# Two attention stages: low maxima kept on chip, V loaded by batch, and another order of the banded stage's work

## The chip, the cores and the metric

The kernel runs on one core of one Trainium2 chip. The metric is device time in microseconds (us) of one execution, taken as the median of the runs shown.

## What is computed

The input x has 4 sequences of 2048 tokens with 256 channels. Four residual blocks follow one another, each on a layer norm of x: banded attention (16 heads of 16 channels, each token sees 32 tokens to either side), a linear layer with scaled integer weights, causal attention with sines and cosines added to queries and keys, and the same linear layer again.

```
x = x + banded_attention(layernorm(x)) @ w_proj + b_proj
x = x + (layernorm(x) @ CB.T) * (SCB / 127) + bias
x = x + causal_attention(layernorm(x)) @ Wo
x = x + (layernorm(x) @ CB.T) * (SCB / 127) + bias
```

## The kernel before

The program runs six phases one after the other, with a barrier between them: a setup, three token phases (which project to queries, keys and values, and apply the linear layers), and between these two attention phases, "window" (the banded one) and "causal", both written by `attention_phase`. The change touches only that function, the constants, and the scratch tensors that the program hands to it.

**Steps, groups, units.** An attention phase has 16 steps; a step is 4 heads of one sequence. Queries are cut into 4 groups of 512. A *unit* is a piece of a group's keys: in the banded stage a group is one unit (4 a step), in the causal stage a group has 4 to 16 units (40 a step). The work of one unit is called a *slot* here.

**What a unit does.** Exact scores need the maximum of each query's scores first. *Jobs* (L918 to 936, 8 a slot in the banded stage) compute scores with queries on the partitions into one of three banks of a ring (`M_RING`), and VectorE reduces each bank to maxima (`part`, L1016, L1025, L1029). When a group is done, VectorE reduces `part` to `top` (L1036), and POOL negates it and splits it into three bf16 parts (L1059 to 1067). TensorE *turns* the 48 columns of parts in one matmul with the identity (L950) into a bank of the same ring; ScalarE copies the 48 x 128 result to `low` (L981). SP stores `low` to a scratch tensor in device memory (L829) and, one slot later in its program, fetches it (L794) as three rows of `QA`, rows 96 to 98, for all four heads. The same rows of `KA` are ones (L989, L990, L1048), so that the matmul of the *scores* (L880, L885), with keys on the partitions, subtracts the maximum: a contraction over 99 rows. ScalarE takes the exponential of two heads at a time (L964), and the *values* (L909, L914) multiply the probabilities with V, which has a column of ones for the sums. ScalarE copies the result (L974) and SP stores it (L847, L849).

**Order.** `order` is TensorE's program, written slot by slot (L753 to 767). In slot n stand, in this order: the scores of two heads of unit n - LEAD, half of the jobs of unit n, the scores of the other two heads, the rest of the jobs but two, the values of unit n - LEAD - 1, the last two jobs, and the turn of the group whose jobs ended one slot before (banded) or two (causal). `LEAD` (L662) is the number of slots by which the maxima run ahead of the scores: 4 in the banded stage, 20 in the causal one. The jobs, turns and banks are matched by semaphores: a use of a bank waits for the reader of the use three before.

**SP's queue.** SP issues every transfer, in the order of its program: at slots 0 and 1 of a step (counted in the scores' units) the six transfers of Q and the six of K for two steps on (256 KB each, three buffers, L722), at slot 2 V for the next step (L731; in the banded stage two transfers of 544 KB, in rows of 272 bytes, since each row holds 4 heads of 17 numbers), in each slot with a turn the store of `low` and the fetch of the turn before, and every second slot the outputs.

Of the kernel before, what the change touches and what calls it, by code (L numbers as in the profile page):

```python
# [13 lines left out]
P = 128  # L14
# [20 lines left out]
ROWS = 6 * D  # L35
VW = D + 1
# [19 lines left out]
def constants():  # L56
# [22 lines left out]
    win_k = np.where(win_k, 0.0, NEG).astype(f)  # L79
    idx = np.arange(S, dtype=f)  # L80
# [9 lines left out]
            "pos_t": pos_t, "spread": np.ascontiguousarray(spread)}  # L90
# [529 lines left out]
def attention_phase(nc, con, w, scr, tag, windows, score_scale):  # L620
# [41 lines left out]
    LEAD = U if windows else U // 2  # L662
# [5 lines left out]
    with ExitStack() as ctx:  # L668
# [4 lines left out]
        V_LOADS = VT // NT  # L673
        OUTS = HG + 1
        V = m.sb("V", [P, BUFS, VT, HG, VW])
# [5 lines left out]
        neg = m.sb("neg", [P, HG, TG])  # L681
        rest = m.sb("rest", [P, HG, TG])
        top_parts = m.sb("top_parts", [P, 2, PARTS, HG, TG], BF16)
        low = m.sb("low", [PARTS * HG * TG, LOWS, P], BF16)
# [16 lines left out]
        ones_set = [m.sem(f"ones_set{k}") for k in range(BUFS)]  # L701
# [4 lines left out]
        v_in = [m.sem(f"v_in{k}") for k in range(BUFS)]  # L706
        low_kept = [m.sem(f"low_kept{i}") for i in range(LOWS)]
        low_in = [[m.sem(f"low_in{k}_{g}") for g in range(QG)] for k in range(BUFS)]
# [16 lines left out]
        def load_v(sp, step, buf, arrived):  # L725

            src = scr["v"].rearrange("s (t c) -> s t c", t=STEPS)[:, step]

            for i, first in enumerate((0, WQ) if windows else (PAD,)):
                dst = V[:, buf, i:VT:2] if windows else V[:, buf]  # L730
                sp.dma_start(dst.rearrange("p u j c -> p u (j c)"),  # L731
                             src[first:first + S].rearrange("(u p) c -> p u c", p=P)).then_inc(arrived, 16)


# [19 lines left out]
        for n, k, u in slots():  # L754
# [30 lines left out]
        with nc.Block() as block:  # L785
            @block.sync
            def _(sp):
                n_low = 0

                def fetch(n):  # L790

                    k, g = n // QG, n % QG
                    sp.wait_ge(low_kept[n % LOWS], 16 * (n // LOWS + 1))
                    sp.dma_start(QA[ROWS:ROWS + PARTS, k % BUFS, :, PAD + g * GW:PAD + (g + 1) * GW],  # L794
                                 scr["low"][n % (BUFS * QG)]).then_inc(low_in[k % BUFS][g], 16)

# [14 lines left out]
                load(sp, 0, 0, qk_in[0])  # L811
                sp.wait_ge(qk_in[0], 16 * ROW_LOADS)
                load(sp, 1, 1, qk_in[1])
                load_v(sp, 0, 0, v_in[0])
                for n, k, u in slots():

                    if u == 0 and 0 < k < STEPS:

                        sp.wait_ge(s_done, 2 * k * U)
                        if k >= 2:  # L820
                            sp.wait_ge(pv_done, (k - 1) * U)
                    if u < 2 and 0 <= k < STEPS - 2:
                        load(sp, k + 2, (k + 2) % BUFS, qk_in[(k + 2) % BUFS], operands=(u,))
                    if u == 2 and 0 <= k < STEPS - 1:
                        load_v(sp, k + 1, (k + 1) % BUFS, v_in[(k + 1) % BUFS])
# [31 lines left out]
            def _(pe):  # L857
                n_half = n_pv = 0

                def scores(k, u, half):  # L860
# [3 lines left out]
                    if half == 0 and u == last_unit.get(g - 1, -1) + 1:  # L864

                        pe.wait_ge(low_in[buf][g], 16 * arrivals(k))
                    if half == 0 and u == 0 and k < BUFS:
                        pe.wait_ge(mask_set, 1)
                        pe.wait_ge(ones_set[k], 1)
                    if n_half >= 2:  # L870
                        pe.wait_ge(exp_done, n_half - 1)
                    for i in range(2):
                        j = 2 * half + i
                        bank = s_bank[:, n_half % 2, i, :]
                        if windows:
                            v = 0 if g == 0 else 2 if g == QG - 1 else 1
                            pe.matmul(bank, w["ident_b"][:], mask_k[:, v, :], start=True, stop=False)
                            for n in range(GW // WQ):
                                q0 = g * GW + n * WQ
                                last = pe.matmul(bank[:, n * WQ:(n + 1) * WQ], KA[0:ROWS + PARTS, buf, j, q0:q0 + P],  # L880
                                                 QA[0:ROWS + PARTS, buf, j, PAD + q0:PAD + q0 + WQ],
                                                 start=False, stop=(n == GW // WQ - 1))
# [250 lines left out]
```

## Time and profile before

| what | value |
|---|---|
| median of three runs | 2878.63 us (2877.7 to 2879.22) |
| profiled execution, its own time | 2879.87 us |
| its span | 2878.1 us |
| banded stage in it (first transfer issued to the last) | 185.3 to 650.8 us |
| causal stage in it (first transfer issued to the last scores) | 992.3 to 2700 us |
| busy: TensorE, VectorE, ScalarE, POOL | 2599.3, 2138.8, 1701.8, 488.5 us |
| mean granted clock of TensorE | 0.954 |

The busy times are sums over six phases with different limits, so they say little about one of them; a stage is read from its own stretch. PE is TensorE's matmuls, PEld its weight loads (which run beside the matmuls), DVE is VectorE, ACT is ScalarE, SP is the queue that issues the transfers. A granted clock of 1.0 is 2.4 GHz, 0.5 is 1.2 GHz. In a row of waits or of a timeline, the name behind the arrow is what ended the wait. Matmuls are pipelined, so the durations of neighbours overlap, and the distance between two starts is what one costs.

### The profile page before, as it was taken

To read this page: it belongs to the slowest core of one execution; us is meant where nothing else is said; L and a number is where in the kernel's file an instruction comes from. 1 tells how busy PE (TensorE), PEld (TensorE's weight loads), DVE (VectorE), ACT (ScalarE), POOL (GpSimd) and SP (SyncE) were. 2 spreads that over 40 slices of the span, in tenths; PEclk is the share of its full clock that TensorE was granted. 3 is DMA by queue.
4 is the path that set the end of the run, shared out by engine and by line. 5 is a ranking of instruction groups with operands and counts; after the bars stand their busy time and mean duration, and the time that the engine had idled before them with its cause. 6 is when DMAs were issued, how large, how long until landed. Compare 5 with 4: busy or idle time off the path is not lost. (4 is left out here: it accounts for less than half of the span.)

```text
span 2878.1 us, 60829 instructions
## 1 busy us (share of the span) xinstructions
PE 2599.3 (90%) x22340; PEld 1356.0 (47%) x22404; DVE 2138.8 (74%) x6715; ACT 1701.8 (59%) x2375; POOL 488.5 (17%) x1075
## 2 busy tenths in 40 slices
PE   6957777776999699999999999999999999999688
PEld 5844555565998523333333333333333333333278
DVE  5657777764665498888888888888888888888056
ACT  6943444453666427667666667666666666666533
POOL 4641111114554400000000000000000000000043
PEclk9978899898999869999999999999999999999899
DMA  7778888867774650220221122022022022000384
GB/s 239 258 224 170 195 185 181 190 127 225 219 215 138 201 110 6 62 62 20 45 62 45 19 62 58 7 62 59 6 62 62 19 45 62 14 7 10 82 249 144
DMA packets 289473, 302.78 MB, mean 105 GB/s; under 512 B 133268, under 2 KB 243128, under 8 KB 289144
## 3 DMA queue, kind: packets, MB, share of 16 engines
q1 hardware_dynamic: 289176, 298.90, 41.0%
q8 instruction: 177, 2.90, 0.5%
q14 instruction: 120, 0.98, 0.1%
HBM read 193.16 MB, written 105.66 MB: 104 GB/s over the span
## 5 line engine op out<-in xcount | busy, mean ns | idle before, releaser
L964 ACT ACTIVATE causal_probs<-causal_s_bank 128x1024 f32<-128x1024 f32 (+3 forms) x1280 | 1087.0, 893 | 483.7 <-PE causal_s_bank L885 333.2
L1029 DVE TENSOR_REDUCE causal_part<-causal_m_bank 128x1 f32<-128x512 f32 x1536 | 972.5, 684 | 131.5 <-PE causal_m_bank L935 124.6
L935 PE MATMUL causal_m_bank<-causal_KA,causal_QA 96*128 96x512 bf16 (+3 forms) x2560 | 778.0, 357 | 33.6 <-DMA causal_KA<-k_parts 25.4
L885 PE MATMUL causal_s_bank<-causal_QA,causal_KA 99*128 99x512 bf16 (+3 forms) x2560 | 706.5, 348 | 4.3 <-DMA causal_QA<-low_maxima 2.2
L914 PE MATMUL causal_o_bank<-causal_probs,causal_V 128*17 128x512 f32 (+3 forms) x5120 | 591.9, 534 | 0.4 <-ACT causal_probs L964 0.4
L1025 DVE CUSTOM_DVE_ANT_0 causal_junk<-causal_m_bank,causal_mask_q 128x128 bf16<-128x128 f32 (+3 forms) x1024 | 445.9, 486 | 99.8 <-PE causal_m_bank L935 95.6
L935 PEld LDWEIGHTS causal_m_bank<-causal_KA,causal_QA 96*128 96x128 bf16 x2560 | 204.0, 97 | 666.7 <-DVE causal_part L1029 325.0
L1016 DVE CUSTOM_DVE_ANT_0 window_junk<-window_m_bank,window_mask_q 128x192 bf16<-128x192 f32 x1024 | 294.3, 352 | 110.6 <-PE window_m_bank L931 106.8
L885 PEld LDWEIGHTS causal_s_bank<-causal_QA,causal_KA 99*128 99x128 bf16 x2560 | 241.9, 98 | 189.7 <-ACT causal_probs L964 21.0
L1059 POOL TENSOR_SCALAR causal_neg<-causal_top 128x16 f32<-128x16 f32 x64 | 16.2, 253 | 1573.7 <-DVE causal_top L1036 1573.7
L964 ACT ACTIVATE window_probs<-window_s_bank 128x1024 f32<-128x1024 f32 x128 | 130.5, 1023 | 172.4 <-PE window_s_bank L880 172.4
L889 PE MATMUL causal_s_bank<-causal_mask_k,ident_b 128*128 128x128 bf16 x1024 | 204.0, 220 | 0.0
L880 PE MATMUL window_s_bank<-window_QA,window_KA 99*128 99x64 bf16 x2048 | 113.4, 202 | 89.3 <-DMA window_QA<-low_maxima 83.1
L931 PE MATMUL window_m_bank<-window_KA,window_QA 96*128 96x192 bf16 x1024 | 148.5, 270 | 42.0 <-DMA window_KA<-k_parts 28.0
L914 PEld LDWEIGHTS causal_o_bank<-causal_probs,causal_V 128*17 128x17 f32 x5120 | 84.8, 95 | 200.4 <-issue 182.2
L889 PEld LDWEIGHTS causal_s_bank<-causal_mask_k,ident_b 128*128 128x128 bf16 x1024 | 100.9, 99 | 49.9 <-issue 0.6
L880 PEld LDWEIGHTS window_s_bank<-window_QA,window_KA 99*128 99x128 bf16 x2048 | 101.8, 105 | 38.5 <-issue 13.5
L931 PEld LDWEIGHTS window_m_bank<-window_KA,window_QA 96*128 96x128 bf16 x1024 | 79.6, 105 | 76.4 <-DVE window_part L1016 37.2
L442 DVE TENSOR_TENSOR middle_R<-middle_qk_bank,middle_parts 128x512 f32<-128x512 f32 x64 | 44.0, 690 | 77.4 <-ACT middle_parts L521 77.4
L573 PE MATMUL last_y_bank<-proj_b,last_at 128*128 128x256 f32 x256 | 65.5, 414 | 38.2 <-POOL last_at L457 32.9
L601 PE MATMUL middle_qk_bank<-middle_xT_q,qkv_b 128*128 128x512 f32 x384 | 99.6, 395 | 0.0
L601 PE MATMUL first_qk_bank<-first_xT_q,qkv_a 128*128 128x512 f32 x384 | 96.2, 400 | 1.4 <-DVE first_xT_q L432 1.4
(159 smaller groups left out, 2850.6 us busy)
## 6 DMA issues: line engine op xcount, KB each, us to landing
window_QA<-q_parts SPq DMA_DIRECT2D x96, 256.0 KB, 5.2
window_KA<-k_parts SPq DMA_DIRECT2D x96, 256.0 KB, 5.3
causal_QA<-q_parts SPq DMA_DIRECT2D x96, 256.0 KB, 5.2
causal_KA<-k_parts SPq DMA_DIRECT2D x96, 256.0 KB, 5.6
window_V<-values SPq DMA_DIRECT2D x32, 544.0 KB, 8.2
q_parts<-first_parts SPq DMA_DIRECT2D x32, 384.0 KB, 2.9
k_parts<-first_parts SPq DMA_DIRECT2D x32, 384.0 KB, 2.9
q_parts<-middle_parts SPq DMA_DIRECT2D x32, 384.0 KB, 2.8
```

The source lines that it names most:

```text
L573: last = pe.matmul(bank, at[:, g % A_RING, c, rows], w[w_proj][:, c, :], start=(c == 0 and not bias), stop=(c == KC - 1))
L601: last = pe.matmul(qk_bank[n_qk % QKB][:], w[w_qkv][:, w_half, c, i * P:(i + 1) * P], xT["q"][:, g % 2, x_half, c, :], start=(p == 0 and n ...
L880: last = pe.matmul(bank[:, n * WQ:(n + 1) * WQ], KA[0:ROWS + PARTS, buf, j, q0:q0 + P], QA[0:ROWS + PARTS, buf, j, PAD + q0:PAD + q0 + WQ] ...
L885: last = pe.matmul(bank[:, off:GW], KA[0:ROWS + PARTS, buf, j, PAD + kb * P:PAD + (kb + 1) * P], QA[0:ROWS + PARTS, buf, j, PAD + g * GW + ...
L889: last = pe.matmul(bank[:, off:off + P], w["ident_b"][:], mask_k[:], start=False, stop=True)
L914: last = pe.matmul(o_bank[32 * j:32 * j + VW, off:GW], V[:, buf, kb, j, :], probs[:, n_pv % 2, j, off:GW], start=first, stop=(u == last_un ...
L931: last = pe.matmul(bank[:, x * KW:(x + 1) * KW], q_tile(t + x), KA[0:ROWS, buf, j, (t + x) * P:(t + x) * P + KW], start=True, stop=True)
L935: last = pe.matmul(bank[:, h * n:(h + 1) * n], q_tile(t, j + h), KA[0:ROWS, buf, j + h, PAD + c * GW:PAD + c * GW + n], start=True, stop=True)
L964: act.activation(probs[:, n_pv % 2, 2 * half:2 * half + 2, off:GW], s_bank[:, n_half % 2, :, off:GW], ACT.Exp, scale=score_scale).then_inc ...
L1016: ins = dve.tensor_tensor_reduce(junk[:, n_job % 2, x * KW:(x + 1) * KW], bank[:, x * KW:(x + 1) * KW], mask_q[:, v, x * KW:(x + 1) * KW], ...
L1025: ins = dve.tensor_tensor_reduce(junk[:, n_job % 2, h * n:(h + 1) * n], bank[:, h * n:(h + 1) * n], mask_q[:, GW - n:GW], 1.0, LOWEST, ALU ...
L1029: ins = dve.tensor_reduce(part[:, j, t, c:c + 1], bank[:, 0:n], AX, ALU.max)
```

## The change

Four edits, all in `attention_phase`:

- **Low maxima on chip.** The turn is four matmuls, one per 128 queries, each with 12 columns (3 parts x 4 heads), into rows 96 to 107 of a bank of 512 columns. ScalarE copies these 12 x 512 to `low`, and POOL copies them from there into rows 96 to 107 of QA for all four heads (`place`). KA's rows 96 to 107 select a head's own three rows: ones in these, zeros in the others, loaded from a constant by one transfer per buffer in the place of the memsets. The scores contract over 108 rows. The store, the fetch and the scratch tensor go.
- **V by batch.** V holds all 16 heads of a sequence (rows of 1088 bytes). It is loaded once a batch of 4 steps, group by group; the banded stage has one buffer (each group is loaded when the last step's values of that group are done), the causal stage two.
- **Order in the banded stage.** Scores of one head, one job, scores of one head, one job, and so on, two jobs behind the fourth head, then the values, the last three jobs and the turn. The causal order stays.
- **Lead in the banded stage.** 3 slots, not 4.

```diff
+    own_top = np.zeros((PARTS, HG, HG, S // 2), np.uint32)
+    for j in range(HG):
+        own_top[:, j, j] = 0x3F803F80
...
-    LEAD = U if windows else U // 2
+    LEAD = U - 1 if windows else U // 2
...
-        V = m.sb("V", [P, BUFS, VT, HG, VW])
+        V = m.sb("V", [P, V_BUFS, VT, H, VW])
...
-        neg = m.sb("neg", [P, HG, TG])
+        neg = m.sb("neg", [P, TG, HG])
...
-        low = m.sb("low", [PARTS * HG * TG, LOWS, P], BF16)
+        low = m.sb("low", [P, LOWS, GW], BF16)
...
+        def load_v(sp, batch, g):
+
+            src = scr["v"].rearrange("s (b c) -> s b c", b=B)[:, batch]
+            if batch:
+                sp.wait_ge(v_in[g], 16 * V_LOADS * batch)
+            tiles = VT // QG
+            for i, first in enumerate((0, WQ) if windows else (PAD,)):
+                dst = V[:, batch % V_BUFS, g * tiles + i:(g + 1) * tiles:V_LOADS]
+                first += g * GW
+                sp.dma_start(dst.rearrange("p u h c -> p u (h c)"),
+                             src[first:first + GW].rearrange("(u p) c -> p u c", p=P)).then_inc(v_in[g], 16)
+
+        def next_values(n):
+
+            v = n - LEAD - 1
+            if windows:
+                return [(v // U // NG + 1, v % U, v + 1)] if 0 <= v < (STEPS - NG) * U and v // U % NG == NG - 1 else []
+            return [(v // U // NG + 1, g, v // U * U) for g in range(QG)
+                    ] if 0 <= v < (STEPS - NG) * U and v % (NG * U) == 0 else []
...
-            if exp_at(k):
-                order.append((k, "scores", (u, 0)))
-            order += todo[:(before + 1) // 2]
-            if exp_at(k):
-                order.append((k, "scores", (u, 1)))
-            order += todo[(before + 1) // 2:before]
+            if windows:
+                upto = [1, 2, 3, 5] if k >= 0 else [2, 4, 6, 8]
+                before = min(upto[-1], len(todo))
+            else:
+                upto = [0, (before + 1) // 2, (before + 1) // 2, before]
+            for j in range(HG):
+                if exp_at(k):
+                    order.append((k, "scores", (u, j)))
+                order += todo[upto[j - 1] if j else 0:upto[j]]
...
                 load(sp, 0, 0, qk_in[0])
+                for buf in range(BUFS):
+                    sp.dma_start(KA[TOP_ROWS, buf, :, PAD:PAD + S], con["own_top"].bitcast(BF16)).then_inc(own_in, 16)
                 sp.wait_ge(qk_in[0], 16 * ROW_LOADS)
                 load(sp, 1, 1, qk_in[1])
-                load_v(sp, 0, 0, v_in[0])
+                for g in range(QG):
+                    load_v(sp, 0, g)
                 for n, k, u in slots():
+                    for batch, g, done in next_values(n):
+                        if done:
+                            sp.wait_ge(pv_done, done)
+                        load_v(sp, batch, g)
...
-                    for _ in turned_in(n):
-
-                        sp.wait_ge(low_done, n_low + 1)
-                        sp.dma_start(scr["low"][n_low % (BUFS * QG)].rearrange("r j (t q) -> (r j t) q", t=TG),
-                                     low[:, n_low % LOWS, :]).then_inc(low_kept[n_low % LOWS], 16)
-                        n_low += 1
-                    for x, g in turned_in(n - 1):
-                        fetch(x * QG + g)
...
-                        pe.matmul(bank_of(k, what, x)[0:PARTS * HG * TG, 0:P],
-                                  top_parts[:, n % 2].rearrange("p r j t -> p (r j t)"), w["ident_b"][:],
-                                  start=True, stop=True).then_inc(top_turned, 1)
+                        for t in range(TG):
+                            last = pe.matmul(bank_of(k, what, x)[TOP_ROWS, t * P:(t + 1) * P],
+                                             top_parts[:, n % 2, t].rearrange("p r j -> p (r j)"), w["ident_b"][:],
+                                             start=True, stop=True)
+                        last.then_inc(top_turned, 1)
...
-                            act.wait_ge(low_kept[n % LOWS], 16 * (n // LOWS))
-                        act.activation(low[:, n % LOWS, :], bank_of(k, "turn_top", g)[0:PARTS * HG * TG, 0:P],
+                            act.wait_ge(low_in, n - LOWS + 1)
+                        act.activation(low[TOP_ROWS, n % LOWS, :], bank_of(k, "turn_top", g)[TOP_ROWS, :],
                                        ACT.Copy).then_inc(low_done, 1)
...
+                def place(n):
+
+                    pool.wait_ge(low_done, n + 1)
+                    pool.tensor_copy(QA[TOP_ROWS, n // QG % BUFS, :, PAD + n % QG * GW:PAD + (n % QG + 1) * GW],
+                                     low[TOP_ROWS, n % LOWS, :].unsqueeze(1).broadcast_to([TOPS, HG, GW])
+                                     ).then_inc(low_in, 1)
+
                 for n in range(QG * STEPS):
...
+                        pool.wait_ge(low_in, n)
...
+                    place(n)
```

## Rows read from the trace of the kernel before

**Rows 1.** Stretches: length, busy us of PE, PEld, DVE, ACT, POOL; clock; DMA share; GB/s.

```profile
185.00:206.00 21.00, 0.00 (x1) 0.03 (x2) 15.49 (x5) 0.00 (x0) 8.41 (x5) 0.50 0.89 216
254.00:630.00 376.00, 286.38 (x6494) 216.83 (x6550) 275.78 (x1860) 161.09 (x225) 60.61 (x280) 0.90 0.84 180
1050.00:2660.00 1610.00, 1602.36 (x10983) 566.08 (x10982) 1377.00 (x3539) 1101.02 (x1363) 66.09 (x305) 1.00 0.18 39
```

**Rows 2.** Waits, 254 to 630 us: total us, times, longest us.

```profile
PE window_s_bank L880 <- DMA window_QA<-low_maxima: 72.5, 29, 5.0
```

**Rows 3.** Timeline of PE: start us, us, line, what it does, count, wait before it.

```profile
231.09 0.63 PE L880 MATMUL window_s_bank<-window_QA,window_KA 99*128 99x64 bf16 x8 [6.60 <-DMA window_QA<-low_maxima]
...
242.32 0.24 PE L950 MATMUL window_m_bank<-ident_b,window_top_parts 128*48 128x128 bf16 x1
...
243.41 0.66 PE L931 MATMUL window_m_bank<-window_KA,window_QA 96*128 96x192 bf16 x6
243.90 0.38 PE L877 MATMUL window_s_bank<-window_mask_k,ident_b 128*128 128x512 bf16 x1
...
244.81 0.56 PE L931 MATMUL window_m_bank<-window_KA,window_QA 96*128 96x192 bf16 x4
245.59 0.34 PE L931 MATMUL window_m_bank<-window_KA,window_QA 96*128 96x192 bf16 x2 [0.22 <-DVE window_part L1016]
245.86 1.09 PE L909 MATMUL window_o_bank<-window_probs,window_V 128*17 128x64 f32 x64
246.88 0.50 PE L931 MATMUL window_m_bank<-window_KA,window_QA 96*128 96x192 bf16 x4
247.31 0.24 PE L950 MATMUL window_m_bank<-ident_b,window_top_parts 128*48 128x128 bf16 x1
249.29 0.40 PE L880 MATMUL window_s_bank<-window_QA,window_KA 99*128 99x64 bf16 x8 [1.74 <-DMA window_QA<-low_maxima]
```

**Rows 4.** Timeline of SP's queue in the banded stage: start us, us of issuing, transfer, count.

```profile
407.05 4.84 SPq L731 DMA_DIRECT2D window_V<-values  x2
412.26 1.91 SPq L829 DMA_DIRECT2D low_maxima<-window_low  x1
```

**Rows 5.** Waits of SP's queue, 254 to 630 us, its longest sum.

```profile
SPq L829 <- ACT window_low L981: 8.2, 13, 1.8
```

**Rows 6.** Timeline of DVE in slots of jobs alone: two tops in succession.

```profile
215.90 0.22 DVE L1036 TENSOR_REDUCE window_top<-window_part 128x16 f32<-128x64 f32 x1
...
220.59 0.22 DVE L1036 TENSOR_REDUCE window_top<-window_part 128x16 f32<-128x64 f32 x1
```

**Rows 7.** Stretches, as in rows 1: loads of X; of Q, K, V; an isolated V.

```profile
21.00:27.00 6.00, 0.00 (x0) 0.00 (x0) 3.57 (x16) 1.76 (x4) 3.29 (x8) 1.00 1.10 351
206.00:226.00 20.00, 16.16 (x67) 5.20 (x67) 18.73 (x132) 0.81 (x3) 3.61 (x17) 0.50 1.03 210
1376.00:1380.00 4.00, 4.00 (x27) 0.90 (x25) 3.49 (x6) 2.89 (x5) 0.00 (x0) 1.00 0.96 150
```

**Rows 8.** POOL's groups by form: count, busy us, mean ns of one, idle before.

```profile
L482 POOL TENSOR_TENSOR first_parts<-first_R,first_parts 128x512 bf16<-128x512 f32 x64 | 74.2, 1168 | 47.1 <-DVE first_R L442 24.9 <-ACT first_parts L525 21.7 <-issue 0.2
L457 POOL TENSOR_TENSOR middle_at<-middle_at,middle_inv 128x1024 f32<-128x1024 f32 x16 | 38.3, 2392 | 22.6 <-DMA middle_inv<-attn_inv 17.5 <-DMA middle_at<-attn_out 5.1
...
L1063 POOL TENSOR_TENSOR window_rest<-window_neg,window_top_parts 128x16 f32<-128x16 f32 x64 | 14.1, 220 | 5.4
...
L1048 POOL MEMSET window_KA<- 3x8192 bf16 x1 | 6.9, 6919 | 0.1
```

**Rows 9.** ACT's groups by form: count, busy us, mean ns of one.

```profile
L974 ACT ACTIVATE window_o_sb<-window_o_bank 128x512 f32<-128x512 f32 x64 | 38.2, 597 | 64.8 <-PE window_o_bank L909 64.7
...
L981 ACT ACTIVATE window_low<-window_m_bank 48x128 bf16<-48x128 f32 x64 | 17.3, 270 | 46.6 <-PE window_m_bank L950 46.1
```

**Rows 10.** Timeline of PE in the causal stage: matmuls of 128 columns.

```profile
1509.37 0.22 PE L889 MATMUL causal_s_bank<-causal_mask_k,ident_b 128*128 128x128 bf16 x1
1509.43 0.22 PE L885 MATMUL causal_s_bank<-causal_QA,causal_KA 99*128 99x128 bf16 x1
```

More of the change, by code:

```diff
@@ L858, in _, with scores @@
                 n_half = n_pv = 0
-                def scores(k, u, half):
+                def scores(k, u, j):
                     nonlocal n_half
@@ L863, in scores @@
                     buf = k % BUFS
-                    if half == 0 and u == last_unit.get(g - 1, -1) + 1:
-                        pe.wait_ge(low_in[buf][g], 16 * arrivals(k))
-                    if half == 0 and u == 0 and k < BUFS:
+                    if j == 0 and u == last_unit.get(g - 1, -1) + 1:
+                        pe.wait_ge(low_in, k * QG + g + 1)
+                    if j == 0 and u == 0 and not k:
                         pe.wait_ge(mask_set, 1)
-                        pe.wait_ge(ones_set[k], 1)
@@ L870, in scores @@
-                    if n_half >= 2:
+                        pe.wait_ge(own_in, 16 * BUFS)
+                    if n_half >= 2 and j % 2 == 0:
                         pe.wait_ge(exp_done, n_half - 1)
[L872 to L882, printed above, removed]
-                        else:
-                            diag = kb >= TG * g
-                            last = pe.matmul(bank[:, off:GW], KA[0:ROWS + PARTS, buf, j, PAD + kb * P:PAD + (kb + 1) * P],
-                                             QA[0:ROWS + PARTS, buf, j, PAD + g * GW + off:PAD + (g + 1) * GW],
-                                             start=True, stop=not diag)
-                            if diag:
-                                last = pe.matmul(bank[:, off:off + P], w["ident_b"][:], mask_k[:],
-                                                 start=False, stop=True)
@@ L891, in scores @@
-                    last.then_inc(s_done, 1)
-                    n_half += 1
+                    bank = s_bank[:, n_half % 2, j % 2, :]
+                    if windows:
+                        v = 0 if g == 0 else 2 if g == QG - 1 else 1
+                        pe.matmul(bank, w["ident_b"][:], mask_k[:, v, :], start=True, stop=False)
+                        for n in range(GW // WQ):
+                            q0 = g * GW + n * WQ
+                            last = pe.matmul(bank[:, n * WQ:(n + 1) * WQ], KA[0:ROWS + TOPS, buf, j, q0:q0 + P],
+                                             QA[0:ROWS + TOPS, buf, j, PAD + q0:PAD + q0 + WQ],
+                                             start=False, stop=(n == GW // WQ - 1))
+                    else:
+                        diag = kb >= TG * g
+                        last = pe.matmul(bank[:, off:GW], KA[0:ROWS + TOPS, buf, j, PAD + kb * P:PAD + (kb + 1) * P],
+                                         QA[0:ROWS + TOPS, buf, j, PAD + g * GW + off:PAD + (g + 1) * GW],
+                                         start=True, stop=not diag)
+                        if diag:
+                            last = pe.matmul(bank[:, off:off + P], w["ident_b"][:], mask_k[:],
+                                             start=False, stop=True)
@@ L894, in values @@
+                    if j % 2:
+                        last.then_inc(s_done, 1)
+                        n_half += 1
                 def values(k, u):
@@ L896, in values @@
                     g, kb, _, off = units[u]
-                    buf = k % BUFS
+                    buf = k // NG % V_BUFS
+                    first = u == last_unit.get(g - 1, -1) + 1
                     pe.wait_ge(exp_done, 2 * n_pv + 2)
-                    if u == 0:
-                        pe.wait_ge(v_in[buf], 16 * V_LOADS * arrivals(k))
-                    first = u == last_unit.get(g - 1, -1) + 1
+                    if first and k % NG == 0:
+                        pe.wait_ge(v_in[g], 16 * V_LOADS * (k // NG + 1))
                     if first and not k * QG + g:
```

54 lines of the change are left out of this document (18 added, 36 removed).

## The prediction

> **What bounds the kernel now.** I read the stages first [rows 1]. In the steady part of the banded stage, 254 to 630 us, the kernel runs 56 slots, so one takes 376 / 56 = 6.71 us. TensorE is busy for 286.38 / 56 = 5.11 us of it, VectorE for 4.92: nobody fills the slot, so the slot is a wait. In the causal stage TensorE is busy for 1602 of 1610 us; whatever is added to its queue there is paid for in full. The reader should see two stages with opposite limits.
>
> The waits name the banded one [rows 2]: at the head of a slot TensorE stood 72.5 us, in 29 pieces, for the transfer that puts the low maxima into QA. Its timeline [rows 3] shows the price of one slot with and without it: from the turn at 242.32 to the turn at 247.31 are 4.99 us without; the next scores then come 1.74 us late. Why the transfer is late is in SP's queue [rows 4]: the two transfers of V hold the queue for 4.84 us, and the store of the low maxima, a 12 KB transfer standing behind them, takes 1.91 us to issue. SP hardly waits for anybody: its longest sum is 8.2 us in 376 [rows 5]. It is busy issuing, and the store and the fetch, which need two trips through it, are always behind something bigger. The transfers themselves fill 0.84 of the DMA engines in this stretch [rows 1].
>
> **The change, part by part.**
>
> *Low maxima on chip.* Per group of 512 queries it removes a store, a fetch and the wait for them, from SP and from TensorE's path. It adds three things.
>
> TensorE: four turns in the place of one. Matmuls of 128 columns follow one another every 0.06 us [rows 10], so 3 x 0.06 = 0.18 us a group. The longer contraction (108 rows for 99) moves the same columns: nothing.
>
> ScalarE: the copy grows from 128 to 512 columns; the same engine's copy of 512 columns takes 597 ns against 270 [rows 9]: 0.33 us a group. It is hidden, since ScalarE is busy for 161 of 376 us in the banded stage and for 1101 of 1610 in the causal one [rows 1]; without that cover it would be 64 x 0.33 = 21 us a stage.
>
> POOL: a copy of 12 x 512 into four heads, 2048 elements a partition. The trace has no such copy. From below: the memset of 8192 elements takes 6919 ns, 0.84 ns an element, which makes 1.7 us. From above: the two-input operation takes 1168 ns for 512 and 2392 ns for 1024 elements, 2.4 ns each, which makes 4.9 us [rows 8]. A copy writes like the memset and reads one operand where the other reads two; half of 2.4 ns would be 2.5 us. I take 2.2 us, between the memset and that half.
> The Trainium skill, GPSIMD Engine Reference, section 4.1, calls one-input operations roughly line-rate there and sends two-input ones to VectorE; its section 3.1 has bodies of 1.03 and of 1.8 cycles an element, which by its clock would be an estimate of 1.8 or of 3.1 us. By the first the sum below stands, by the second the first rival's 2839 us; no row of this trace decides.
>
> The POOL copy also closes a ring: POOL's five small operations wait for the copy before, TensorE's turn for POOL, ScalarE for the turn, the next copy for ScalarE. One round is the copy, plus 5 operations of 60.61 / 280 = 0.22 us [rows 1] with 0.08 us between them [rows 8] (1.4 us), plus the turns (0.24 us [rows 3] + 0.18), plus 0.60 us on ScalarE and three hand-overs of 0.08: 2.67 us + copy. With 2.2 us it is 4.87 us, just under the slot worked out below. A copy above 2.4 us sets the slot. Queued behind the waiting turn are the scores of the next slot, so the whole of TensorE would wait. In the causal stage a group passes once in 1610 / 64 = 25 us and the scores run 20 slots behind: the round is hidden there whatever the copy costs.
>
> *V by batch.* The same bytes in rows of 1088 bytes where they were 272. In the stretches of [rows 7], an isolated V transfer moves 150 GB/s (the third), and transfers with rows of 1 KB to 128 partitions move 351 (the first). V's 1.114 MB a step then take 3.2 us, not 7.4. At the start of the stage Q, K and V together, 4.26 MB, needed 20 us (the second); less V's 7.4 leaves 12.6 us for Q and K. With 0.5 MB of outputs (2.1 us) and 0.3 us of small ones a step of four slots needs 18.2 us of the engines: 4.55 us a slot. That is under the slot but not by much; I allow 5 us for collisions. SP is rid of V's long issues in every step. In the last step of a batch it now waits, in each of four slots, for the values that read the old V before it loads the new; behind that wait in its queue stand the loads of Q and K for two steps on, which at a lead of three slots have four or five slots (20 to 25 us) to land, and the outputs, which wait for the same values anyway. In the causal stage V has two buffers and the engines are 0.18 busy [rows 1]: nothing.
>
> *The order and the lead.* One TensorE slot is two pairs of heads at 0.91 us (243.90 to 244.81), eight jobs at 0.49 / 3 = 0.16, the values at 1.02, the turn at 0.18 (1.09 from the turn at 242.32 to the jobs at 243.41, less a pair) [rows 3]: 4.35 us, and 0.18 for the new turns, 4.53 us. VectorE alone needs 4.69 us a slot, the distance of its tops when it is the limit [rows 6]. In the old order TensorE waited 0.22 us and more for VectorE's reads before the third job of a bunch [rows 3]; single jobs between single heads spread that. So between 4.69 and 4.99 + 0.18 = 5.17; I take 5.05. One slot less of lead removes a slot of jobs alone (4.69) and one of scores and values alone (2 x 0.91 + 1.02 = 2.84) and adds a full one (5.05): 2.5 us won. In the causal stage the order stays as it was.
>
> *Masks of ones by transfer.* The memsets ran while everybody waited for the first load (185 to 206 us: TensorE 0, DMA 0.89 [rows 1]); the three new transfers stand behind that load. Nothing won; at most their 0.6 MB (2.4 us at the rate of Q and K below) lost, if they mixed with it; I take nothing.
>
> *The start.* The wait of 6.60 us for the first low maxima [rows 3] goes. All of V's first batch (4.46 MB, 12.7 us at 351 GB/s) now stands in front of the loads for the third step, which land at about 206 + 3 (ones) + 12.6 + 12.7 + 12.6 = 247 us; its first jobs would be due at about 206 + 3 x 4.69 + 6 (an estimate for the first full slot, since the clock granted there is 0.5 [rows 7]) + 4 x 5.05 = 246. I put 3 us for that, and 1.5 us for the ring of POOL in the last slots.
>
> **The sum**, against the profiled execution (span 2878.1, 2879.87 us in all, 1.2 above the median): banded stage 56 x (6.71 - 5.05) = 93.0; the first wait 6.6; the lead 2.5; the wait at 249.29, 1.7; less 3, 1.5 and 5: 94.3 us won. Causal stage: 64 x 0.18 = 11.5 us lost. Net 82.8: 2797 us, 2796 as a median.
>
> **The rivals.**
>
> *POOL's ring sets the slot* (copy of 2.5 to 3.9 us). For it: the two-input row is far above the memset, and the ring has only 0.2 us to spare; against it: one operand less to read. At 3.1 us the slot is 5.77: 0.72 x 60 lost again, 2839 us. Chance 0.20.
>
> *DMA sets the slot.* If V gains nothing by longer rows, a step needs 22.4 us, 5.6 a slot: 0.55 x 60 - 5 = 28 us less won, 2824. For it: the share of 0.84 now, and 0.96 to 1.03 wherever loads run [rows 7]; against it: 351 GB/s with 1 KB rows. Chance 0.12.
>
> *Slower.* The copy costs what the two-input operation does, 4.9 us: the slot is 7.57, 0.86 above now, 48 us lost in 56 slots, the first items win 9.1 and the causal stage costs 11.5, with 1.5 + 3: 2935 us. It decides from a copy of about 4.0 us on. Chance 0.05.
>
> *It does nothing* (scores wait for POOL as long as for DMA). They may do so up to 4 us of copy without a stall, since the copy starts some 0.9 us into the second slot after the jobs and is due at the third. Chance 0.01.
>
> **How the numbers follow.** Forecast 0.62, the rivals as given. The low end: slots of 4.75 (56 x 0.30 = 17 us more), no start or collision cost (9.5), half of the causal cost (5.7): 2764, rounded to 2766. The high end takes in both middle rivals: 2840. What a measurement can tell from no change is 0.2%, 5.8 us. Faster 0.94, same 0.01, slower 0.05.
>
> **Right or wrong.** Right: the wait of TensorE for low maxima is gone from the list, turns stand about 5.05 us apart, POOL's copy is near 2.2 us, the clock granted in the steady part rises from 0.90 [rows 1]. The causal stage is 8 to 14 us longer. Wrong: TensorE waits for POOL before the turns (ring), or for loads of Q and K before a step's first job (DMA), or the copy is above 2.5 us.

## The result and the profile after

The changed kernel takes 2844.07 us (median of 4 runs, 2840.82 to 2846.77), the kernel before on the same chip 2878.16 (2876.97 to 2879.22): a ratio of 0.9884 [0.9872, 0.9897], 34 us won where 82.8 were forecast. The profiled execution took 2846.77 us, its span is 2845.0.

The stretches of the page, with the columns of [rows 1]: the banded stage from the first full slots to its end, an even and a busy part of it, four microseconds behind a stop, and the causal stage.

```profile
240.00:590.00 350.00, 283.20 (x6822) 220.57 (x6875) 285.68 (x1909) 185.86 (x231) 173.02 (x343) 0.95 0.79 192
272.00:319.00 47.00, 41.80 (x1071) 32.94 (x1080) 44.32 (x300) 29.14 (x36) 27.02 (x54) 1.00 0.81 188
319.00:560.00 241.00, 193.36 (x4635) 150.24 (x4674) 194.00 (x1294) 125.68 (x155) 116.66 (x233) 0.95 0.85 209
246.00:250.00 4.00, 1.95 (x28) 1.34 (x28) 0.74 (x5) 0.60 (x1) 0.00 (x0) 0.50 1.04 220
1050.00:2660.00 1610.00, 1602.78 (x11119) 569.34 (x11117) 1351.93 (x3470) 1125.78 (x1366) 183.02 (x366) 1.00 0.15 35
```

**Where the time went.** Two places in TensorE's timeline split the difference: the first jobs of the banded and of the causal stage. Before, then after:

```profile
1010.28 1.44 PE L935 MATMUL causal_m_bank<-causal_KA,causal_QA 96*128 96x128 bf16 x8 [25.39 <-DMA causal_KA<-k_parts]
```

```profile
207.68 1.12 PE L934 MATMUL window_m_bank<-window_KA,window_QA 96*128 96x192 bf16 x6 [29.52 <-DMA window_KA<-k_parts]
...
233.03 0.39 PE L954 MATMUL window_m_bank<-ident_b,window_top_parts 128*12 128x128 bf16 x4 [0.41 <-DVE window_part L1019]
...
277.26 0.39 PE L954 MATMUL window_m_bank<-ident_b,window_top_parts 128*12 128x128 bf16 x4 [0.41 <-DVE window_part L1019]
282.42 0.39 PE L954 MATMUL window_m_bank<-ident_b,window_top_parts 128*12 128x128 bf16 x4 [0.41 <-DVE window_part L1019]
...
592.17 0.39 PE L954 MATMUL window_m_bank<-ident_b,window_top_parts 128*12 128x128 bf16 x4 [0.41 <-DVE window_part L1019]
...
972.02 1.44 PE L938 MATMUL causal_m_bank<-causal_KA,causal_QA 96*128 96x128 bf16 x8 [28.05 <-DMA causal_KA<-k_parts]
```

Up to the causal stage 1010.28 - 972.02 = 38.3 us are won. The rest of the span is 1872.98 us, where it was 1867.82: 5.2 are lost. That makes 33.1 in all, the difference of the spans. The turns (L954, one a slot) say more. Undisturbed, they stand 282.42 - 277.26 = 5.16 us apart, at every fourth 5.25: 5.18 on average. From the fourth turn to the sixty-third, 59 slots take 592.17 - 233.03 = 359.14 us, 6.09 each. So 59 x (6.09 - 5.18) = 54 us are lost to something that disturbs.

**What disturbs.** The waits of TensorE, 240 to 590 us (columns as in [rows 2]); the wait of 72.5 us for the low maxima is gone, and in its place stand waits for nothing:

```profile
PE window_o_bank L912 <- issue: 22.0, 12, 4.9
PE window_m_bank L954 <- DVE window_part L1019: 21.1, 53, 0.4
PE window_s_bank L882 <- issue: 16.6, 52, 3.1
PE window_m_bank L934 <- issue: 4.7, 2, 3.2
```

"issue" means that the profile shows nothing that ended the wait. Most of the 52 before the scores are pauses of 0.16 us that undisturbed slots have too; the long ones I call stops. From the fourth turn on there are 16 above 0.5 us, 33.7 us together; in the kernel before there were two, 2.0 us together. The timeline shows a stop in the middle of an instruction stream:

```profile
242.17 0.85 PE L912 MATMUL window_o_bank<-window_probs,window_V 128*17 128x64 f32 x43
247.96 0.83 PE L912 MATMUL window_o_bank<-window_probs,window_V 128*17 128x64 f32 x21 [4.94 <-issue]
248.72 1.14 PE L934 MATMUL window_m_bank<-window_KA,window_QA 96*128 96x192 bf16 x6
...
254.08 0.96 PE L912 MATMUL window_o_bank<-window_probs,window_V 128*17 128x64 f32 x50
258.02 0.41 PE L912 MATMUL window_o_bank<-window_probs,window_V 128*17 128x64 f32 x14 [2.98 <-issue]
```

After 43 of 64 matmuls of one loop TensorE stands for 4.94 us, though all that the loop waits for lies before its first matmul. It resumes at clock 0.50 (1.2 GHz, the fourth stretch above) and stops again at 255.04. The DMA view of 241 to 255 us (queue, kind: packets, MB, share of the engines) holds the clue, with the even stretch of 272 to 319 us behind it:

```profile
q1 hardware_dynamic: 1058, 3.31, 102.7%
q8 instruction: 1, 0.02, 0.6%
...
q1 hardware_dynamic: 3886, 8.66, 79.5%
q8 instruction: 8, 0.13, 1.3%
```

Besides SP's queue (q1) there is a queue of instructions, in packets of 16 KB. While q1 fills the engines its packets begin 10 us apart, at 234.89, 245.10 and 255.10; in the even stretch there is one in 5.9 us. The packet of 245.10 begins 2.9 us before TensorE resumes at 247.96, and that of 255.10 begins 2.9 us before the resume at 258.02. It is so in all 16 stops: a packet begins 2.4 to 3.05 us before the resume, and none in the 6.4 us ahead of that one. Between the two stops TensorE runs 126 matmuls, 126 weight loads and three waits on semaphores, 255 instructions. From each of the 16 stops to the next it runs 254.5 to 255 instructions for each packet that begins, whether that is one packet or nine. So every stop stands where one packet's worth of instructions ends.

That gave three theories. **A, code fetch:** TensorE's instructions come over the same DMA engines; full of Q, K and V, they bring code later than a slot of 5.16 us uses it. The Trainium skill, Runtime: NRT & Kernel Launch, section "Instruction fetch mechanics", has code refilled in blocks of 16 KiB, 256 instructions; the 255 between the stops agree. It calls the cost of crossing from one block to the next "mostly hidden"; here it is not. **B, late loads:** the loads themselves land late and hold up the slots. **C, order and lead:** the new order makes slots uneven.

### The profile page after: what moved, and what is told of

It is laid out like the page before. It is cut to its first block and busy times, and to the rows that moved or that the text cites. A ratio compares the mean times of both kernels' runs of the same rounds, so it can differ in the third digit from the quotient of the medians.

```text
span 2845.0 us, 61463 instructions
## 1 busy us (share of the span) xinstructions
PE 2595.0 (91%) x22724; PEld 1366.3 (48%) x22788; DVE 2120.7 (75%) x6711; ACT 1745.6 (61%) x2375; POOL 720.5 (25%) x1201
## 5 line engine op out<-in xcount | busy, mean ns | idle before, releaser
L887 PE MATMUL causal_s_bank<-causal_QA,causal_KA 108*128 108x512 bf16 (+3 forms) x2560 | 706.7, 348 | 2.2 <-ACT causal_probs L969 1.7
L1019 DVE CUSTOM_DVE_ANT_0 window_junk<-window_m_bank,window_mask_q 128x192 bf16<-128x192 f32 x1024 | 300.6, 353 | 80.4 <-PE window_m_bank L934 79.6
L887 PEld LDWEIGHTS causal_s_bank<-causal_QA,causal_KA 108*128 108x128 bf16 x2560 | 242.3, 98 | 193.5 <-ACT causal_probs L969 24.0
L1055 POOL COPY causal_QA<-causal_low 12x2048 bf16<-12x2048 bf16 x64 | 120.9, 1890 | 225.9 <-ACT causal_low L986 225.9
L1055 POOL COPY window_QA<-window_low 12x2048 bf16<-12x2048 bf16 x64 | 120.9, 1890 | 163.6 <-ACT window_low L986 163.6
L882 PE MATMUL window_s_bank<-window_QA,window_KA 108*128 108x64 bf16 x2048 | 106.4, 195 | 20.0 <-issue 17.8
L882 PEld LDWEIGHTS window_s_bank<-window_QA,window_KA 108*128 108x128 bf16 x2048 | 98.9, 100 | 43.5 <-issue 15.5
L487 POOL TENSOR_TENSOR middle_parts<-middle_R,middle_parts 128x512 bf16<-128x512 f32 x64 | 74.5, 1164 | 122.1 <-ACT middle_parts L530 118.3
L986 ACT ACTIVATE causal_low<-causal_m_bank 12x512 bf16<-12x512 f32 x64 | 37.8, 590 | 103.1 <-PE causal_m_bank L954 103.0
```

Of the source, the lines that this page charges most:

```text
L487: pool.tensor_tensor(parts[:, n_qk % RING, 2, :], R[:, n_qk % RING, :], parts[:, n_qk % RING, 1, :], ALU.subtract).then_inc(low_done, 1)
L882: last = pe.matmul(bank[:, n * WQ:(n + 1) * WQ], KA[0:ROWS + TOPS, buf, j, q0:q0 + P], QA[0:ROWS + TOPS, buf, j, PAD + q0:PAD + q0 + WQ], ...
L887: last = pe.matmul(bank[:, off:GW], KA[0:ROWS + TOPS, buf, j, PAD + kb * P:PAD + (kb + 1) * P], QA[0:ROWS + TOPS, buf, j, PAD + g * GW + o ...
L1019: ins = dve.tensor_tensor_reduce(junk[:, n_job % 2, x * KW:(x + 1) * KW], bank[:, x * KW:(x + 1) * KW], mask_q[:, v, x * KW:(x + 1) * KW], ...
L1055: pool.tensor_copy(QA[TOP_ROWS, n // QG % BUFS, :, PAD + n % QG * GW:PAD + (n % QG + 1) * GW], low[TOP_ROWS, n % LOWS, :].unsqueeze(1).bro ...
```

## The experiments

Each is the changed kernel with one edit, compared with the kernel before on its chip, four kernels to a chip.

**1. Undo parts.** `e4_low_only` undoes lead, order and V by batch; `e7_v_step` undoes V by batch alone, `e6_old_order` the order, `e5_lead4` the lead.

```diff
-    LEAD = U - 1 if windows else U // 2
+    LEAD = U if windows else U // 2
...
-        V = m.sb("V", [P, V_BUFS, VT, H, VW])
+        V = m.sb("V", [P, BUFS, VT, HG, VW])
...
-            if windows:
-                upto = [1, 2, 3, 5] if k >= 0 else [2, 4, 6, 8]
-                before = min(upto[-1], len(todo))
-            else:
-                upto = [0, (before + 1) // 2, (before + 1) // 2, before]
+            upto = [0, (before + 1) // 2, (before + 1) // 2, before]
...
```

> The kernel before with the low maxima on chip as the only edit (V by step in rows of 272 bytes, the old order, lead 4). Theory A: the engines have more to do a step than in the changed kernel (V 7.4 us for 3.2), so the stops are at least as many: 2845 to 2865 us. Rival C: without the fine order and the short lead the slots are even, at 5.17 us: below 2825 us.

> The changed kernel with V by step again (rows of 272 bytes, three buffers, one load a step at its third slot), the rest as changed. Theory A: no burst of V at the start and at the batch changes, but 4 us more of the engines in every step: stops spread over all steps; 2838 to 2852 us, near the changed kernel and near the run with the low maxima alone. If V by batch was a clear gain, this is above 2860 us.

> The changed kernel with the old order in the banded stage (two heads, three jobs, two heads, three jobs, values, two jobs), lead 3 and V by batch kept. By the slots that do not stop, the new order is worth nothing (5.17 us with it, 5.14 in the run with the low maxima alone): 2838 to 2850 us. If the prediction's step was right and the new order removed waits for VectorE: 10 us slower, above 2852 us.

> The changed kernel with the maxima four slots ahead, not three. By the sum of the prediction 2.5 us are lost, ratio 0.989. If the lead decides how late the loads come (one slot less between the issue of Q and K and their first jobs), more than that is lost: ratio 0.991 or above, with waits of TensorE for DMA before a step's first job. If stops of the code fetch make up for both, no difference: 0.986 to 0.990.

| kernel | median us | ratio | stops above 0.5 us in the profiled execution, sum |
|---|---|---|---|
| low maxima alone | 2842.32 | 0.9896 [0.9873, 0.9918] | 21.9 |
| V by step | 2837.49 | 0.9884 [0.986, 0.9907] | 18.3 |
| old order | 2826.18 | 0.9838 [0.9815, 0.9861] | 28.2 |
| lead 4 | 2839.03 | 0.989 [0.9861, 0.9918] | 28.3 |

Low maxima on chip alone win what the whole change wins (their 2842 us lie just under the 2845 at which A's range began). V by batch and the lead are worth nothing that these runs can tell, and the order costs rather than wins: the old one came out below both ranges expected for it, and with it undisturbed turns stand 5.14 us apart. Stops come in all four, so C falls. With the low maxima alone they are spread over the stage; with V by batch most of them gather at the start and where the batch changes.

Transfers that land late cost something too in three of the four. With the low maxima alone VectorE stands still for the sums of an earlier step, and in six places TensorE stands behind it, 12.6 us together. With V by step and with lead 4 VectorE waits so as well (10.4 and 14.6 us), and with lead 4 TensorE also waits for K itself. VectorE with the low maxima alone, 230 to 600 us, then TensorE with lead 4, 240 to 590 us:

```profile
DVE window_step_sums L988 <- DMA window_step_sums<-attn_sums: 17.3, 7, 4.6
```

```profile
PE window_m_bank L934 <- DMA window_KA<-k_parts: 6.0, 3, 2.6
```

In the changed kernel VectorE has one such wait, of 4.5 us, and TensorE none for K behind the first load.

**2. Take loads away.** `e2_no_qk` loads no Q and K from the fourth step on in the banded stage, `e3_no_v` no V after the first batch; the waits for these loads go too, and both compute on with what is there.

```diff
-                    if u < 2 and 0 <= k < STEPS - 2:
+                    if u < 2 and 0 <= k < STEPS - 2 and (not windows or k + 2 < BUFS):
...
-                    for batch, g, done in next_values(n):
+                    for batch, g, done in ([] if windows else next_values(n)):
```

> The changed kernel without the loads of Q and K from the fourth step of the banded stage on (its scores then use old data there). Theory A: after the start no long backlog is left but V's, all slots after the first dozen stand at 5.16 to 5.25 us, total 2795 to 2805 us. Rival B: the same. Rival C (order and lead): slots stay uneven, total stays within 10 us of 2844 us.

> The changed kernel with V of the banded stage loaded for the first batch alone (the later batches use old values). Theory A: long slots remain only where Q and K alone back up (few) and at the start; the uneven stretches at the three batch changes (slots 17 to 22, 33 to 38, 49 to 54) become even, total 2815 to 2830 us. Rival C: no change, 2840 to 2848 us.

Without Q and K: 2799.1 us, 0.975 [0.9713, 0.9786]; without V: 2819.59, 0.9831 [0.9803, 0.9859]. Without Q and K one stop is left, the 4.94 us at the start; all but three of the slots behind the start take 5.16 to 5.25. TensorE's waits for nothing, 240 to 560 us:

```profile
PE window_s_bank L882 <- issue: 7.5, 46, 0.3
PE window_o_bank L912 <- issue: 5.3, 2, 4.9
```

So the loads do it: 0.9884 - 0.975 of 2878 us, 39 us, hang on Q and K. Whether by their lateness (B) or by filling the engines (A) is still open.

**3. Fewer instructions, the same bytes.** `e11_half_values` multiplies values in 32 matmuls of 128 columns in the place of 64 of 64 (two windows of 64 queries against the V of the first, so its sums are others); the columns, and every transfer, stay.

```diff
-                        for n in range(GW // WQ):
+                        for n in range(0, GW // WQ, 2):
...
-                                last = pe.matmul(o_bank[32 * j:32 * j + VW, n * WQ:(n + 1) * WQ],
+                                last = pe.matmul(o_bank[32 * j:32 * j + VW, n * WQ:(n + 2) * WQ],
...
-                                                 probs[:, n_pv % 2, j, n * WQ:(n + 1) * WQ], start=True, stop=True)
+                                                 probs[:, n_pv % 2, j, n * WQ:(n + 2) * WQ], start=True, stop=True)
```

> The changed kernel with the values of a banded slot computed by 32 matmuls of 128 columns, not 64 of 64 (each uses V rows that are right for one half of its columns alone, so the banded output is not the reference's). Transfers, order, columns and waits as before; TensorE has about 176 instructions a slot (weight loads counted), not 240. Theory A (its code arrives too slowly while loads fill the engines): a quarter less code to fetch, so the stops shrink or go: total 2805 to 2825 us. Rival B (the loads are late, or the full engines slow everybody): the transfers are the same, so no change, 2838 to 2848 us.

2803.34 us, 0.976 [0.9739, 0.9782]: as good as without Q and K, though they are loaded. Stretch 240 to 560 us (columns of [rows 1]), the instruction queue and TensorE's waits for nothing in it:

```profile
240.00:560.00 320.00, 277.35 (x5150) 210.73 (x5200) 290.21 (x1946) 192.02 (x238) 177.67 (x357) 0.98 0.85 211
...
q8 instruction: 42, 0.69, 0.9%
...
PE window_s_bank L882 <- issue: 9.7, 50, 1.2
PE window_o_bank L912 <- issue: 4.9, 3, 2.5
```

The same stretch of the changed kernel:

```profile
240.00:560.00 320.00, 256.55 (x6172) 199.54 (x6219) 257.22 (x1717) 167.31 (x207) 155.69 (x311) 0.95 0.84 206
...
q8 instruction: 50, 0.82, 1.2%
```

Two things to read. The engines are as full (0.85 and 0.84), so full engines alone do not set the slot, and loads that came late would come as late here: B falls for the changed kernel. And matmuls with weight loads per packet are (5150 + 5200) / 42 = 246 here, (6172 + 6219) / 50 = 248 there: the packets go with TensorE's instructions, so they are its code. Stops fall from 33.7 us to 6.7.

**4. The same bytes, which nobody needs.** `e14_idle_bytes` is the counterpart: Q and K from the third step on go into the third buffer, which nobody reads.

```diff
+                    if windows and u < 2 and 0 <= k < STEPS - 2:
+                        if k:
+                            sp.wait_ge(spare_in[u], 16 * 6 * k)
+                        load(sp, k + 2, 2, spare_in[u], operands=(u,))
...
-                    buf = k % BUFS
+                    buf = k % (2 if windows else BUFS)
```

> The changed kernel, but in the banded stage the Q and K loads from the third step on go, at the same places in SP's program and with the same bytes, into the third buffer, which nobody reads; the steps from the third on compute with Q and K of the first two (so the output leaves out their own queries and keys). Nothing in the kernel waits for these bytes. Code fetch starved by full DMA engines: the stops without a releaser stay as in the changed kernel, 25 to 35 us of them between 240 and 590 us, slots of 6 to 10 us among slots of 5.17; ratio to before 0.986 to 0.990, as the changed kernel's 0.988. Loads that land late: nothing waits, as without Q and K loads; slots of 5.16 to 5.25 all along, stops at the start alone, ratio 0.974 to 0.977.

2840.5 us, 0.9881 [0.9859, 0.9903], the changed kernel's ratio. TensorE's waits, 240 to 560 us, and its first long stop:

```profile
PE window_o_bank L917 <- issue: 17.4, 10, 4.9
PE window_s_bank L887 <- issue: 7.2, 7, 2.9
PE window_m_bank L939 <- issue: 2.1, 2, 1.7
```

```profile
243.82 0.84 PE L917 MATMUL window_o_bank<-window_probs,window_V 128*17 128x64 f32 x43
249.60 0.83 PE L917 MATMUL window_o_bank<-window_probs,window_V 128*17 128x64 f32 x21 [4.94 <-issue]
```

The same stop, after the same 43 matmuls, from bytes that no engine's work waits for. From each stop to the next TensorE here runs 256 instructions for each packet that begins. With experiment 3 this settles it for A in the changed kernel.

**5. Spread the loads.** If full engines starve the fetch, loads spread thinly over a step should not. `e1_spread` issues three transfers a slot in the place of six in two slots of four.

```diff
-                    if u < 2 and 0 <= k < STEPS - 2:
+                    if windows and 0 <= k < STEPS - 2:
+                        load(sp, k + 2, (k + 2) % BUFS, qk_in[(k + 2) % BUFS], operands=(u // 2,),
+                             rows=slice(u % 2 * 3, u % 2 * 3 + 3))
+                    if not windows and u < 2 and 0 <= k < STEPS - 2:
```

> The changed kernel, with the twelve loads of Q and K of a step of the banded stage issued three a slot in four slots, not six a slot in two. Same bytes, same work. Theory A (TensorE runs out of its own instructions, whose fetch stands behind a long backlog of loads, and stops in the middle of a slot): the backlog is shorter in three of four steps, so most stops go; mean slot from 6.07 us towards 5.3 to 5.5, total 2800 to 2815 us. Rival B (the loads themselves are late, the engines cannot carry the bytes): K lands up to two slots later than now, so no gain or some microseconds slower, 2840 to 2860 us. Rival C (the fine order and the short lead make the slots uneven): no change, 2840 to 2848 us.

2854.84 us, 0.9939 [0.9923, 0.9956]: worse, and in the range that was expected for B. Between one batch change and the next all slots but one are even, 5.16 to 5.25, as A says, and stops fall to 17.3 us. But at the three changes of V's batch K is now late, and B's wait shows by name (TensorE, 240 to 560 us):

```profile
PE window_m_bank L937 <- DMA window_KA<-k_parts: 19.8, 3, 7.0
```

`e9_paced` spreads them only in steps without a load of V, keeps six a slot ahead of V in the others, and loads V's first batch one group a slot, the constant of ones behind the first of them. `e12_paced_ones_first` has that constant back in its place, and `e13_paced_old_order` has the old order too.

```diff
+                    if windows and 0 <= k < STEPS - 2:
+                        if k and k % NG != NG - 1:
+                            load(sp, k + 2, (k + 2) % BUFS, qk_in[(k + 2) % BUFS], operands=(u // 2,),
+                                 rows=slice(u % 2 * 3, u % 2 * 3 + 3))
+                        elif u < 2:
+                            load(sp, k + 2, (k + 2) % BUFS, qk_in[(k + 2) % BUFS], operands=(u,))
...
+                    if windows and 0 < n - LEAD + 1 < QG:
+                        load_v(sp, 0, n - LEAD + 1)
```

> The changed kernel with other issue times in the banded stage: loads of Q and K three a slot except in the first step and in the steps that also load V (there six in each of the first two slots, and ahead of V in SP's program); V's first batch group by group, one a slot; the constant with the ones behind Q, K and V's first group. Same bytes, same work. Theory A: even slots in the 11 steps without V, no late K at the batch changes, the start a little better: total 2805 to 2822 us. Rival B (bytes): 2838 to 2850 us.

> The paced loads again (three transfers of Q or K a slot in steps without V, six in each of the first two slots and ahead of V in steps with V, V's first batch one group a slot), but with the constant of ones at its place in the changed kernel, ahead of the second step's loads. Code fetch: the slot of 21.25 us for the constant goes, the rest stays as with the paced loads: 12 to 16 us less than these (ratio 0.988 there), that is ratio 0.982 to 0.984, stops between 240 and 590 us of 14 to 22 us. If what was won between was only a delay that the late start had hidden (loads further ahead), the slots after the start lengthen again and the ratio stays at 0.986 to 0.989.

> The same paced loads and the old order of TensorE's work (two heads, half of the jobs, two heads, the others). If the order is worth nothing, as base slots of 5.14 against 5.17 say: the same as the paced loads with the constant first, to 0.3%, or 2 us less (60 slots by 0.03). If the new order spares waits: 5 us or more above it.

| kernel | median us (range) | ratio |
|---|---|---|
| paced | 2838.91 (2831.34 to 2843.06) | 0.9882 [0.9855, 0.9909] |
| paced, ones first | 2840.67 (2823.91 to 2849.09) | 0.9879 [0.9841, 0.9916] |
| paced, old order | 2821.87 (2821.32 to 2824.51) | 0.9822 [0.9806, 0.9839] |

The first missed its 2805 to 2822 us. It lost 14.63 us in one wait for the constant (TensorE, 230 to 260 us):

```profile
PE window_s_bank L889 <- DMA window_KA<-const_own_top: 14.6, 1, 14.6
```

The second does not have this wait and by its median gains nothing. Its trace has the longest stop of all. TensorE's line, then the issue of the second group of V's first batch, with the times to landing of all eight transfers of that batch:

```profile
252.48 1.91 PE L919 MATMUL window_o_bank<-window_probs,window_V 128*17 128x64 f32 x64 [8.28 <-issue]
```

```profile
230.13 2.97 SPq L739 DMA_DIRECT2D window_V<-values  x2
...
DMA to landing us min/median/max: 13.3/16.6/21.6
```

This one is not late code. It stands ahead of all 64 matmuls, where the wait for V lies; the packet of code before it begins at 244.64, 7.8 us before the resume; and the second transfer of V's group, issued at 230.78, lands 21.6 us later at 252.39, 0.09 us before the resume. The first and the third group end waits of 2.09 and 1.68 us in the same way, 0.09 us after they land. So V's first batch, issued one group a slot, comes late: B's wait, which the profile does not name. Without the 8.28 us the stops between 240 and 590 us sum to 20.9, inside the 14 to 22 expected. The expectation of 0.982 to 0.984 missed all the same, and the ratio is that of its alternative, a delay that the wait for the constant had hidden. The runs of this one kernel lie 25 us apart, and the trace is of the longest of them, so the shares are those of one execution.

The third, which has two such waits for V (5.31 and 3.35 us), has the lowest median here of the kernels that compute everything. Its interval lies below that of the changed kernel, but overlaps that of the old order alone (0.9815 to 0.9861), so that pacing wins anything is not shown. It was expected within 0.3% of the second, and is 0.6% below it. In both pairs (this one, and the changed kernel against the old order of experiment 1) the old order is ahead by 0.5 or 0.6%, some 15 us, of which undisturbed slots (5.14 for 5.16) explain 59 x 0.02 = 1.2 us. Whether the rest lies in code that comes late less often is not shown, and why it should is open.

## Why the prediction was wrong

*Low maxima: right.* The wait is gone. POOL's copy and ScalarE's, by form:

```profile
L1055 POOL COPY window_QA<-window_low 12x2048 bf16<-12x2048 bf16 x64 | 120.9, 1890 | 163.6 <-ACT window_low L986 163.6
```

```profile
L986 ACT ACTIVATE window_low<-window_m_bank 12x512 bf16<-12x512 f32 x64 | 37.8, 590 | 95.6 <-PE window_m_bank L954 95.6
```

1.89 us where 2.2 were taken, against the memset's 0.84 ns an element and half the two-input price [rows 8]: the nearer end was the memset. The ring does not bind: POOL waits for ScalarE, not TensorE for POOL. Rival one and the slower rival, both on the copy, are out. Of the two estimates from the Trainium skill, GPSIMD Engine Reference, section 3.1, the measured time is near the lower, 1.8 us.

*The slot: 0.13 us too short.* 5.05 was taken between 4.69 and 5.17; measured 5.18, the upper bound. Single jobs between single heads spread VectorE's work no better: the turn of an even slot still waits 0.41 us for its read. 59 x 0.13 = 7.7 us.

*The step that failed: "That is under the slot but not by much; I allow 5 us for collisions."* The mean need was near: 0.79 of 350 us is 276 us, for some 57 slots 4.8 us, where 4.55 were forecast. But a mean below the slot does not say that nothing waits. Q, K and V come in bunches that fill the engines for more than a slot, and TensorE's code comes the same way. The 5 us were 54. Of these 33.7 are stops; where the other 20 lie is not shown in full, though behind the longest stop TensorE ran at half the clock (0.50 in 246 to 250 us). In number the ring's 2839 us came nearest to the 2844, by luck, since the copy is out. The rival "DMA sets the slot" (2824 us) was nearer in kind, but its mechanism is wrong too: with the same bytes and a quarter fewer instructions (experiment 3) DMA does not set it. None of the signs I had listed (a wait for POOL, a wait for Q and K) appeared; a wait "for issue" was not among them.

It could have been asked of the profile before: it has shares of 0.96 to 1.10 where loads run [rows 7], and its DMA view of 254 to 630 us has the queue:

```profile
q8 instruction: 51, 0.84, 1.1%
```

51 packets in 376 us is one in 7.4 us. At slots of 5.05 it would be one in 5.5. That they came in time before, while TensorE stood for the low maxima, is argued, not shown; experiment 1 shows that with the low maxima on chip, and order, lead and V as they were, the stops are there.

*V by batch, the lead:* 2.5 us for the lead and longer rows for V bought nothing (0.9884 and 0.989 without them). *The start:* 3 us were put for late loads of the third step. No load was late; the stops of 4.94 and 2.98 us stand there. The first jobs came 1.7 us later (207.68 for 206.00). The constant of ones was put at nothing, but that it cost these 1.7 us is not shown: from the stage's first transfer to its first jobs are 20.7 us before and 22.2 here, but 21.5 with the constant issued later (the first paced kernel) and 21.3 to 27.0 in the other experiments.

*The causal stage:* 5.2 us lost, forecast 11.5; the direction holds, the size is half, and the sign of 8 to 14 us did not come. One trace does not fix it well: in the ten experiments with the same causal stage the span from its first jobs on is 1868.9 to 1874.2 us, 1 to 6 more than the 1867.82 before.

A rough sum of the banded stage: 94.3 - 54 + 5 (collisions) - 7.7 - 1.7 + 3 (start) = 38.9 us, measured 38.3 up to the causal stage. It agrees better than it should: the forecast counted 56 slots and this sum 59, and the last values of the banded stage come 41.5 us earlier (604.81 for 646.26), so 3.2 us are lost between the two stages, which the change does not touch.

## What to carry to other kernels

A wait that you remove may have been the time in which something else caught up. Before counting on a slot without waits, compare TensorE's instructions a slot with the stretches in which transfers keep the DMA engines full: its code comes through them. Look for waits on "issue" in mid-loop, a multiple of 255 or 256 instructions apart, and cut the number of instructions or spread the loads. The first worked better here (27 of 34 us of stops gone), though in a kernel whose sums are others; the second moved the trouble to loads that came late. A wait on "issue" ahead of a loop can be for a transfer: compare it with the landings.

## What was not expected of the hardware

TensorE's code moves in packets of 16 KB for some 247 matmuls and weight loads, 255 or 256 instructions with the waits between them, on the engines that move the data. With these at 102.7% the packets began 10 us apart, where an even stretch had one in 5.9 us, and TensorE stood for 0.5 to 4.94 us at a time, each time where a packet's instructions ended. After the longest of these stops it went on at half the clock (0.50 in 246 to 250 us).
